# Four message-passing layers on 12,500 nodes: one unit in sixteen of layer 0 gathered by masks, its products in two column parts, and shorter stages around the loops

## The chip, the cores and the metric

The kernel runs on one core of a Trainium2 chip. The metric is device time in microseconds (us) of one launch. PE is TensorE (matmuls; PEld its weight loads), DVE VectorE, ACT ScalarE, POOL GpSimd, SP the engine that only issues DMAs.

## What is computed

Node features x (12,500 x 32) pass through four graph layers. Each layer takes h = max(layernorm(x), 0) and adds its output to x. There are 212,500 edges (src, dst), sorted by dst.

```python
L0: v = relu([h[src], h[dst], edge_attr] @ W1 + b1) @ W2 + b2      # per edge, 64 then 32 wide
    x += max(segment_max(v, dst), h)
L1: x += relu(norm_dst * segment_sum((h * norm_src)[src], dst) @ weight + bias)
L2: edge MLP with three batch norms on [h[src], edge_attr]; segment_sum to dst; node MLP (96 wide)
L3: r = rel_vec / |rel_vec|;  R = relu(w * w1 + b1) @ w2 + b2       # per edge
    msg = R, r and h[src] combined (a dot and a cross product with r); segment_sum to dst
```

## The kernel before

Edges go in units of U = 512 (TJ = 4 tiles of 128), 416 units in all (`UNITS`). A loop body holds BU = 4 units; `flow` writes bodies 0 and 1 out and loops over the rest. Each engine runs its own program in order, and the engines meet in semaphores. `staged` gives an engine the order of its steps within an iteration: a list of (step, lag), so that in iteration n the engine does step(n - lag), in the order of the list. All inputs of this case fit the `narrow` variant: the nodes of a unit lie within a window of W = 64.

**Layer 0's table** (L550-L620). The product h @ W1[32:64] is made per node in 25 groups of four blocks of 128 nodes: PE turns four blocks (L558), ACT copies them (L575), PE multiplies each block (L564), DVE copies out (L586), SP stores to DRAM.

**Layer 0's edges** (L622-L823). POOL gathers the rows h[src] with four indirect DMAs per unit (L508). PE: `turn` (L690) transposes the rows; ACT copies them to `feat`; PE `hidden` (L702) makes 64 x 512 outputs, ACT the relu, PE `outputs` (L714) makes 32 x 512. DVE's `scan` (L799) takes the running maximum over the edges of a node; PE `turn_run` (L721) turns it, ACT `copy_run` (L762) copies it, PE `window_sums` (L481) puts the last edge of each node into a window, and DVE adds this window to `acc` (L495). DVE also makes the one-hots: `nodes_by_edge` (L782), `last_edges` (L468), `sources` (L811, two instructions), the last of them for PE's `count` (L737). The orders are

```python
PE : (window_sums, 4), (turn_run, 3), (outputs, 2), (hidden, 1), (count, 1), (turn, 0)
DVE: (last_edges, 3), (scan, 2), (add, 4), (nodes_by_edge, 0), (sources, 0)
```

**Layer 1 and layer 2's first pass** gather only four units in five by DMA. The fifth comes from masked products: DVE compares a row of source codes with each of 25 group codes (`mask`, L1032, 128 x 512 in bf16), PE multiplies each mask with the node table in three bf16 pieces (`collect`, L968: 75 matmuls), DVE keeps one quarter (`choose`, L1063), PE folds it. The masks of a whole body have buffers of their own there.

**Between the loops** stand short stages, each in a block that all engines leave together: `layernorm` (L391), `store_table`, `clear_sum` (L379, zeroes the 64 used rows of `acc` before layer 2's second pass), the node MLP of layer 2 (L1676-L1753: first stage with transposes L1683 and products L1689, then three products L1724), and, ahead of layer 3, the loading and normalising of rel_vec (L1774-L1785).

**Layer 3** (L1797-L2060). Per unit, DVE runs `sum_b`, `f_by_r` (L1956: 128 x 288, the products of the gathered vectors with r), `direct`, `cross`, `dot`, `reduce`, `add`, `products` (L1983, L1987); ACT runs `spreads` (three copies, L1859-L1861), `hidden` (L1851) and `hot` (L1870 four times, L1875); PE `weights` (L1896), `window_sums` (L1909-L1912), `fold_outputs` (L1930).

## Time and profile before

| what | value |
|---|---|
| median of 3 runs | 9358.12 us (9348.29 to 9361.12) |
| the profiled execution | 9349.4 us, of which the span 9347.6 us |
| busy | PE 88%, DVE 73%, POOL 63%, ACT 25% |
| mean granted TensorE clock | 0.936 of full speed |
| layer 0's edge loop | 171 to 2344 us |
| layer 1's | 2439 to 4229 us |
| layer 2's two passes | 4370 to 6068 and 6099 to 6651 us |
| layer 3's | 6938 to 9335 us |

The shares are means over stages with different limits, so each stage is read by itself: which engine never waits there, and what the others wait for.

### The profile page before, as it was taken

What the parts mean: (1) busy time and instruction counts of PE and PEld (TensorE: products, weight loads), DVE (VectorE), ACT (ScalarE), POOL (GpSimd) and SP (SyncE); (2) the same over time, 40 slices, a digit from 0 to 9 for tenths busy, and PEclk for the clock granted to TensorE, in tenths of its full rate; (3) what the DMA queues carried; (4) which work ended last, traced back from release to release, by engine and by line L of the source; (5) the groups of instructions that cost most, each with busy time, mean ns of one, the idle gap of its engine ahead of it and who ended that gap; (6) DMA issues with size and microseconds to landing.
All of it is one profiled execution on the core that took longest, in us unless ns stands there. A gap on an engine that the chain in (4) does not pass through costs nothing. (4 is left out here: it accounts for less than half of the span.)

```text
span 9347.6 us, 186902 instructions
## 1 busy us (share of the span) xinstructions
PE 8222.4 (88%) x46089; PEld 3928.4 (42%) x46425; DVE 6785.1 (73%) x15902; ACT 2349.5 (25%) x6051; POOL 5878.0 (63%) x6028
## 2 busy tenths in 40 slices
PE   4888888888599999995999999978759999999998
PEld 3333333333344444444444444466424444444443
DVE  4666666666666666664555555588769999999998
ACT  1222222222000000000111111134334444444444
POOL 2777777777477777772777777600026666666665
PEclk9889888988799999996999999999779999999999
DMA  3322323322322222231333333433111111111112
GB/s 79 67 67 68 67 67 66 67 67 65 32 42 42 41 41 42 41 39 29 76 77 74 76 77 74 72 89 100 45 30 36 35 35 35 35 35 35 35 35 34
DMA packets 687540, 506.54 MB, mean 54 GB/s; under 512 B 377900, under 2 KB 531309, under 8 KB 687342
## 3 DMA queue, kind: packets, MB, share of 16 engines
q1 hardware_dynamic: 464430, 404.31, 16.9%
q0 software_dynamic: 192512, 99.64, 9.5%
q10 hardware_dynamic: 30528, 1.74, 0.2%
q8 instruction: 34, 0.56, 0.0%
q14 instruction: 36, 0.29, 0.0%
HBM read 436.89 MB, written 68.10 MB: 54 GB/s over the span
## 5 line engine op out<-in xcount | busy, mean ns | idle before, releaser
L1840 POOL DMA_INDIRECT rows<-h_table,idx x1664 | 1571.6, 944 | 812.2 <-issue 781.6
L508 POOL DMA_INDIRECT rows<-h_table,idx x1664 | 1643.2, 988 | 601.4 <-issue 493.4
L946 POOL DMA_INDIRECT rows<-h_table,idx x1344 | 1361.1, 1013 | 512.8 <-issue 366.7
L1321 POOL DMA_INDIRECT rows<-h_table,idx x1344 | 1279.6, 952 | 568.5 <-issue 393.9
L1337 PE MATMUL banks<-big 128*128 128x512 bf16 x6132 | 1381.1, 380 | 36.3 <-DVE big L1448 18.9
L968 PE MATMUL banks<-big 128*128 128x512 bf16 x6132 | 1385.2, 380 | 9.5 <-issue 0.4
L1896 PE MATMUL banks<-w2m,hid 128*128 128x384 f32 x3328 | 1270.2, 513 | 87.8 <-ACT hid L1851 77.0
L1337 PEld LDWEIGHTS banks<-big 128*128 128x128 bf16 x6300 | 604.3, 98 | 744.5 <-issue 54.3
L968 PEld LDWEIGHTS banks<-big 128*128 128x128 bf16 x6300 | 605.4, 99 | 703.8 <-issue 8.0
L799 DVE TENSOR_TENSOR_SCAN run<-keep,run,banks 32x512 f32<-32x512 f32 x415 | 525.5, 1266 | 481.3 <-PE banks L714 480.4
L1448 DVE TENSOR_SCALAR big<-code_row,group_code 128x512 bf16<-128x512 int16 x2100 | 658.6, 381 | 295.8 <-DMA code_row<-codes_dram 295.8
L1987 DVE TENSOR_TENSOR big<-banks,f_x 128x384 f32<-128x384 f32 x1664 | 840.9, 546 | 0.0
L1896 PEld LDWEIGHTS banks<-w2m,hid 128*128 128x128 f32 x3328 | 563.5, 189 | 586.0 <-DVE big L1987 335.2
L1032 DVE TENSOR_SCALAR big<-code_row,group_code 128x512 bf16<-128x512 int16 x2100 | 636.6, 369 | 116.8 <-DMA code_row<-codes_dram 116.2
L1983 DVE TENSOR_TENSOR big<-banks,f_d 128x512 f32<-128x512 f32 x832 | 570.3, 685 | 14.0 <-PE banks L1896 1.7
L690 PE MATMUL banks<-ident,rows 128*32 128x128 f32 x1664 | 292.5, 305 | 308.1 <-DMA rows<-h_table,idx 306.4
L1909 PE MATMUL banks<-big,h_nm 128*64 128x512 f32 x1664 | 453.1, 614 | 114.5 <-issue 66.3
L702 PE MATMUL banks<-feat,wzb 128*64 128x512 f32 x832 | 548.5, 747 | 5.7 <-issue 2.8
L1789 POOL MEMSET acc<- 32x12672 f32 x1 | 10.6, 10648 | 850.8 <-PEq L1771 850.8
L714 PE MATMUL banks<-hid,w2x 65*32 65x512 f32 x832 | 512.0, 702 | 0.0
L756 ACT ACTIVATE hid<-banks,cols 64x512 f32<-64x512 f32 x416 | 283.7, 682 | 881.8 <-PE banks L702 881.8
L1010 ACT COPY turn_rows<-banks 128x128 f32<-128x128 f32 x84 | 22.3, 265 | 1812.6 <-PE banks L977 1812.6
(258 smaller groups left out, 11820.8 us busy)
## 6 DMA issues: line engine op xcount, KB each, us to landing
rows<-h_table,idx POOLq DMA_INDIRECT x6016, 2.5
dst_b<-in_dst_row SPq DMA_DIRECT2D x416, 128.0 KB
z<-z_dram SPq DMA_DIRECT2D x416, 128.0 KB, 2.6
dist<-in_dist SPq DMA_DIRECT2D x416, 128.0 KB
feat<-in_eaT SPq DMA_DIRECT2D x752, 64.0 KB
z_dram<-z SPq DMA_DIRECT2D x336, 128.0 KB, 2.3
keep<-keep_dram SPq DMA_DIRECT2D x416, 64.0 KB
by_edge<-in_eaT SPq DMA_DIRECT2D x416, 64.0 KB, 1.8
```

The lines of the kernel that those rows point to most:

```text
L508: pool.indirect_dma_start(out=rows_of(u, j), out_offset=None, in_=table, in_offset=bass.IndirectOffsetOnAxis(ap=idx[:, u // 2, (u % 2) * T ...
L702: last = pe.matmul(ps[2][0:64, :], wzb[:, u % 2, :], feat[:, u % 2, :], start=True, stop=True)
L946: pool.indirect_dma_start(out=rows[:, u, j, :], out_offset=None, in_=h1_table, in_offset=bass.IndirectOffsetOnAxis(ap=idx[:, u // 2, (u % ...
L968: last = pe.matmul(ps[5][:, :], table[:, k, g * P:(g + 1) * P], masks[:, g, :], start=(g == 0 and k == 0), stop=(g == GROUPS - 1 and k == 2))
L1032: last = v.tensor_scalar(masks[:, g, :], code_row[:], group_code[:, g:g + 1], None, ALU.is_equal)
L1321: pool.indirect_dma_start(out=rows[:, u // 2, j, u % 2, :], out_offset=None, in_=h_table, in_offset=bass.IndirectOffsetOnAxis(ap=idx[:, u ...
L1337: last = pe.matmul(ps[4][:, :], table[:, k, g * P:(g + 1) * P], masks[:, g, :], start=(g == 0 and k == 0), stop=(g == GROUPS - 1 and k == 2))
L1448: last = v.tensor_scalar(masks[:, g, :], code_row[:], group_code[:, g:g + 1], None, ALU.is_equal)
L1840: pool.indirect_dma_start(out=rows[:, u, j, :], out_offset=None, in_=h_table, in_offset=bass.IndirectOffsetOnAxis(ap=idx[:, u // 2, (u % 2 ...
L1896: pe.matmul(ps[j][:, 0:384], hid[:, u % 2, j * P:(j + 1) * P], w2m[:], start=True, stop=True).then_inc(r_done, 1)
L1983: v.tensor_tensor(cut[:, j:j + 2, 0:256].rearrange("p j (a v) -> p j a v", v=16), banks[:, j:j + 2, 0:256].rearrange("p j (a v) -> p j a v ...
L1987: v.tensor_tensor(cut[:, j, 256:640].rearrange("p (u o v) -> p u o v", o=3, v=16), ps[j][:, 256:384].rearrange("p (u v) -> p u v", v=16).u ...
```

## The change

Layer 0's loop body now has B0 = 16 units; there are 26 bodies. In each, units 0 to 14 are gathered by DMA into five slots of rows, and unit 15 by masked products as in layer 1. In units 0 to 14 DVE makes one or two of the 25 masks (`CHUNKS0`: five units with one, ten with two) in two slots, and PE `collect`s them with three matmuls each. The code row of the next body is loaded when unit 15 comes up on SP. The 512 columns of `hidden` and `outputs` are split in two halves of 256 that stand in different column parts of the array (and, for `outputs`, in different row parts); ACT's relu then is 128 x 256; `scan` runs as two halves of 32 x 256 with `last_edges` between them; `copy_run` leaves ACT and becomes `add_bias` on DVE. `keep` now holds 0 or -1e30 and is added rather than multiplied.

Around the loops: layer 0's table takes one transpose and one matmul per group of four blocks, with the next group turned ahead; so does the first node stage of layer 2 (one transpose, four copies on ACT). `acc` is zeroed by POOL inside `layernorm`; `clear_sum` is gone. Layer 1's node product and L1689 now contract 128 rows instead of 33 and 65. rel_vec is loaded and its squares summed by POOL during layer 2's second pass, the root is taken by ACT after it, and the reciprocal (DVE) and the scaling (POOL) run beside the last node product. In layer 3, `f_by_r` leaves DVE: ACT makes it with twelve ACTIVATEs of 128 x 24 per unit, each scaled by one column of r; `direct` and `cross` change places, and `f_r` has two slots. The SP loads at the start grow by five small ones.

```diff
-        def clear_sum(rows):
...
-                def _(v):
-                    v.memset(acc[0:rows, :], 0.0)
...
+                if clear:
+                    @block.gpsimd
+                    def _(pool):
+                        for lo, hi in clear:
+                            pool.memset(acc[lo:hi, :], 0.0)
...
-                        if g >= 2:
-                            pe.wait_ge(copied, g - 1)
-                        for j in range(n):
-                            last = pe.transpose(ps[g % 2][0:D, j * P:(j + 1) * P], h_nm[:, 4 * g + j, :], ident[:])
-                        last.then_inc(turned, 1)
+                        if g + 1 < NG:
+                            turn(g + 1)
...
-                        for j in range(n):
-                            last = pe.matmul(ps[2 + g % 2][:, j * 64:(j + 1) * 64], hT[:, g % 2, j * P:(j + 1) * P],
-                                             wb[:], start=True, stop=True)
-                        last.then_inc(prod, 1)
+                        pe.matmul(ps[2 + g % 2][:, 0:n * 64], hT[0:n * D, g % 2, :],
+                                  wb4[0:n * D, 0:n, :].rearrange("p j f -> p (j f)"), start=True, stop=True).then_inc(prod, 1)
...
+                            if u == B0 - 1:
+                                sp.wait_ge(masked, (B0 - 1) * (i + 1))
+                                sp.sem_inc(sp_go, 1)
+                                load_code(i + 1)
...
+                        def collect(i, u):
+                            if u == B0 - 1:
+                                return
+                            if u == 0 and not (isinstance(i, int) and i == 0):
+                                pe.wait_ge(chose, i)
+                            pe.wait_ge(masked, (B0 - 1) * i + u + 1)
+                            for n, g in enumerate(CHUNKS0[u]):
+                                for k in range(3):
+                                    last = pe.matmul(ps[7][:, :], table[:, k, g * P:(g + 1) * P], masks[:, u % 2, n, :],
+                                                     start=(g == 0 and k == 0), stop=(g == GROUPS - 1 and k == 2))
+                            last.then_inc(collected, 1)
...
+                            for h in range(2):
+                                o, e = ps[2][h * 64:(h + 1) * 64, 0:U // 2], slice(h * U // 2, (h + 1) * U // 2)
+                                if narrow:
+                                    last = pe.matmul(o, wzb[:, u % 2, :], feat[:, u % 2, e], start=True, stop=True)
...
+                            pe.sem_inc(pe_go, 1)
+                            for h in range(2):
+                                last = pe.matmul(ps[3][h * D:(h + 1) * D, 0:U // 2], w2x[h * 64:(h + 1) * 64, :],
+                                                 hid[h * 64:(h + 1) * 64, u % 2, :], start=True, stop=True)
+                            last.then_inc(v_done, 1)
...
-                        unit, drain = staged(((window_sums, 4), (turn_run, 3), (outputs, 2), (hidden, 1), (count, 1),
-                                              (turn, 0)))
-                        flow(pe, unit, tail=drain)
+                        unit, drain = staged(((window_sums, 4), (turn_run, 3), (collect, 0), (outputs, 2), (hidden, 1),
+                                              (count, 1), (turn, 0)), bu=B0)
...
-                    def copy_run(i, u):
-                        wait_units(a, run_turned, i, u)
-                        wait_units(a, summed, i, u, 2)
-                        a.copy(runT[:, u % 2].rearrange("p j f -> p (j f)"), ps[4][:, 0:TJ * D]).then_inc(run_copied, 1)
...
+                    step = Chain(v, sem("table_step"))
+                    step(v.memset(table[:, :, NB * D:GROUPS * P], 0.0))
+                    for lo in (0, NB // 2):
+                        part = slice(lo, lo + NB // 2)
+                        for k in range(3):
+                            cut = table[:, k, lo * D:(lo + NB // 2) * D].rearrange("p (c f) -> p c f", f=D)
+                            left = h_nm[:, part, :] if k == 0 else rest
+                            step(v.tensor_copy(cut, left))
+                            if k < 2:
+                                step(v.tensor_tensor(rest, left, cut, ALU.subtract))
+                    v.sem_inc(table_ready, 1)
...
+                        def mask(i, u):
+                            if u == B0 - 1:
+                                return
+                            if u >= 2:
+                                v.wait_ge(collected, (B0 - 1) * i + u - 1)
+                            elif not (isinstance(i, int) and i == 0):
+                                v.wait_ge(collected, (B0 - 1) * i)
+                            v.wait_ge(code_in, 16 * (i + 1))
+                            for n, g in enumerate(CHUNKS0[u]):
+                                last = v.tensor_scalar(masks[:, u % 2, n, :], code_row[:], group_code[:, g:g + 1], None, ALU.is_equal)
+                            last.then_inc(masked, 1)
...
+                        def scan(i, u, h):
...
+                                v.wait_ge(ran, (i * B0 + u) * 2 + h)
+                            e = slice(h * U // 2, (h + 1) * U // 2)
+                            carry = run[:, (u + 1) % 2, U - 1:U] if h == 0 else run[:, u % 2, U // 2 - 1:U // 2]
+                            v.tensor_tensor_scan(run[:, u % 2, e], keep[:, u % 2, e], ps[3][h * D:(h + 1) * D, 0:U // 2],
+                                                 0.0 if start else carry, ALU.add, ALU.max).then_inc(ran, 1)
+                        def add_bias(i, u):
+                            wait_units(v, run_turned, i, u, bu=B0)
+                            wait_units(v, summed, i, u, 2, bu=B0)
+                            v.tensor_tensor(runT[:, u % 2], ps[4][:, 0:TJ * D].rearrange("p (j f) -> p j f", f=D),
+                                            b2_row[:].unsqueeze(1).broadcast_to([P, TJ, D]), ALU.add).then_inc(run_copied, 1)
...
-                        unit, drain = staged(((last_edges, 3), (scan, 2), (add, 4), (nodes_by_edge, 0), (sources, 0)))
...
+                        unit, drain = staged(((mask, 0), (choose, 0), (add_bias, 3), (lambda i, u: scan(i, u, 0), 2), (last_edges, 3),
+                                              (lambda i, u: scan(i, u, 1), 2), (add, 4), (nodes_by_edge, 0), (sources, 0)), bu=B0)
...
-        clear_sum(64)
...
+                    step = Chain(pool, rel_step)
+                    pool.wait_ge(rel_in, 16)
+                    step(pool.tensor_tensor(r3_sq, r3, r3, ALU.mult))
+                    step(pool.tensor_tensor(n2, r3_sq[:, :, 0], r3_sq[:, :, 1], ALU.add))
+                    step(pool.tensor_tensor(n2, n2, r3_sq[:, :, 2], ALU.add))
                 @block.tensor
...
-                        for j in range(min(4, NB - 4 * g)):
-                            last = pe.transpose(ps[g % 2][0:D, j * P:(j + 1) * P], h_nm[:, 4 * g + j, :], ident[:])
-                        last.then_inc(turned, 1)
+                        n = min(4, NB - 4 * g)
+                        pe.transpose(ps[g % 2][0:n * D, 0:P], h_nm[:, 4 * g:4 * g + n, :].rearrange("p c f -> p (c f)"),
+                                     ident[:]).then_inc(turned, 1)
...
-                            pe.matmul(ps[2 + g % 2][0:64, 0:CH], m1w[2][:], acc[0:65, g * CH:(g + 1) * CH],
+                            pe.matmul(ps[2 + g % 2][0:64, 0:CH], m1w[2][:], acc[:, g * CH:(g + 1) * CH],
...
+                        for j in range(min(4, NB - 4 * g)):
+                            last = a.copy(big[64:96, (g * 4 + j) * P:(g * 4 + j + 1) * P], ps[g % 2][j * D:(j + 1) * D, 0:P])
...
+                        @block.gpsimd
+                        def _(pool):
+                            for h in range(2):
+                                e = slice(h * NT // 2, (h + 1) * NT // 2)
+                                pool.wait_ge(inverted, h + 1)
+                                pool.tensor_tensor(r3[:, e, :], r3[:, e, :],
+                                                   length[:, e].unsqueeze(2).broadcast_to([P, NT // 2, 3]), ALU.mult)
                     @block.vector
                     def _(v):
                         if k == 2:
+                            for h in range(2):
+                                e = slice(h * NT // 2, (h + 1) * NT // 2)
+                                v.reciprocal(length[:, e], length[:, e]).then_inc(inverted, 1)
...
-                    v.tensor_reduce(n2, sq, AX_X, ALU.add).then_inc(summed, 1)
-                    v.wait_ge(rooted, 1)
-                    step(v.reciprocal(n2, root))
-                    step(v.tensor_tensor(r3, r3, n2.unsqueeze(2).broadcast_to([P, NT, 3]), ALU.mult))
-                @block.gpsimd
-                def _(pool):
-                    pool.memset(acc[0:D, :], 0.0)
...
+                        wait_units(a, dot_done, i, u, 2)
+                        wait_units(a, x_done, i, u, 2)
+                        for j in range(TJ):
+                            for k in range(3):
+                                a.activation(f_r[:, u % 2, j, :, k], rows[:, u, j, 8:32], ACT.Copy,
+                                             scale=r3[:, bass.ds((i * BU + u) * TJ + j, 1), k])
+                        a.copy(r[:, u % 2], r3[:, bass.ds((i * BU + u) * TJ, TJ), :]).then_inc(f_r_done, 1)
                         a.copy(f_d[:, u % 2, :, 0:8], rows[:, u, :, 0:8])
-                        a.copy(f_x[:, u % 2, :, :, 0:8], rows[:, u, :, 8:32].rearrange("p j (v o) -> p j o v", o=3))
-                        a.copy(r[:, u % 2], r3[:, bass.ds((i * BU + u) * TJ, TJ), :]).then_inc(spread, 1)
+                        a.copy(f_x[:, u % 2, :, :, 0:8], rows[:, u, :, 8:32].rearrange("p j (v o) -> p j o v", o=3)).then_inc(spread, 1)
...
-                        def f_by_r(i, u):
...
-                            v.tensor_tensor(f_r[:].rearrange("p j v (o k) -> p j (v o) k", k=3),
-                                            rows[:, u, :, 8:32].unsqueeze(3).broadcast_to([P, TJ, 24, 3]),
-                                            r[:, u % 2].unsqueeze(2).broadcast_to([P, TJ, 24, 3]), ALU.mult).then_inc(f_r_done, 1)
...
-                            unit, drain = staged(((sum_b, 1), (f_by_r, 0), (direct, 1), (cross, 0), (dot, 0),
+                            unit, drain = staged(((sum_b, 1), (cross, 0), (direct, 1), (dot, 0),
```

## Rows read from the trace of the kernel before

**Rows 1.** Busy time by stage: length, PE, PEld, DVE, ACT, POOL, clock, DMA, GB/s.
```profile
171.00:2344.00 2173.00, 1838.43 (x9984) 752.64 (x9984) 1419.23 (x2499) 632.87 (x1248) 1643.22 (x1664) 0.86 0.30 66
...
6678.00:6751.00 73.00, 70.23 (x148) 17.72 (x148) 31.68 (x51) 14.09 (x25) 0.00 (x0) 0.50 0.00 0
6938.00:9335.00 2397.00, 2264.18 (x10914) 968.16 (x10914) 2329.90 (x5832) 1134.96 (x3744) 1571.58 (x1664) 0.99 0.17 35
```
**Rows 2.** Groups by line, layer 0's gathers: busy us, mean ns, idle before.
```profile
L508 POOL DMA_INDIRECT rows<-h_table,idx x1664 | 1643.2, 988 | 601.4 <-issue 493.4 <-DMA idx<-in_src_t 104.0 <-PE banks L690 4.0
```
**Rows 3.** Timeline of layer 0's loop: start us, length us, engine, line.
```profile
1015.59 1.04 PE L714 MATMUL banks<-hid,w2x 65*32 65x512 f32 x2
...
1016.68 1.27 DVE L799 TENSOR_TENSOR_SCAN run<-keep,run,banks 32x512 f32<-32x512 f32 x1 [1.54 <-PE banks L714]
...
1017.87 0.18 DVE L495 TENSOR_TENSOR acc<-acc,banks 32x64 f32 x1
...
1018.51 0.49 DVE L782 TENSOR_SCALAR feat<-dst_b,node_of 64x512 f32<-64x512 int32 x1 [0.45 <-DMA dst_b<-in_dst_row]
...
1019.03 0.69 DVE L811 TENSOR_TENSOR sh<-iota_b,big 128x512 bf16<-128x512 bf16 x1
...
1020.11 0.42 DVE L468 TENSOR_TENSOR ohl<-iota,by_edge 128x256 f32<-128x256 f32 x1
...
1020.45 1.26 DVE L799 TENSOR_TENSOR_SCAN run<-keep,run,banks 32x512 f32<-32x512 f32 x1
```
**Rows 4.** Timeline of layer 1's loop: code load, masks, choose, collect.
```profile
3000.05 0.35 SPq L898 DMA_DIRECT2D code_row<-codes_dram  x1
...
3003.09 1.97 DVE L1032 TENSOR_SCALAR big<-code_row,group_code 128x512 bf16<-128x512 int16 x6 [1.31 <-DMA code_row<-codes_dram]
...
3029.47 0.75 DVE L1063 SCALAR_TENSOR_TENSOR chosen<-quarter_row,quarter_of,banks 128x512 f32<-128x512 int16 x1 [2.77 <-PE banks L968]
...
3041.00 8.59 PE L968 MATMUL banks<-big 128*128 128x512 bf16 x39
```
**Rows 5.** Timeline: first and last of the seven instructions that cut layer 1's table.
```profile
2425.89 0.14 DVE L1016 MEMSET big<- 128x96 uint32 x1 [26.73 <-PEq L852]
...
2438.53 0.17 DVE L1023 MEMSET turn_rows<- 128x132 f32 x1
```
**Rows 6.** Timeline of layer 3: four matmul instructions in two column parts.
```profile
7604.04 1.09 PE L1912 MATMUL banks<-big,h_nm 128*64 128x512 f32 x4
```
**Rows 7.** Timeline of layer 0's table: one group of 25, and the next group's transposes.
```profile
147.14 1.96 PE L564 MATMUL banks<-wb,hT 32*128 32x64 f32 x8 [0.66 <-ACT hT L575]
149.03 1.03 PE L558 MATMUL banks<-ident,h_nm 128*32 128x128 f32 x4
```
**Rows 8.** Timeline of the short stages: clearing, last node product, rel_vec.
```profile
6088.06 10.62 DVE L379 MEMSET acc<- 64x12672 f32 x1 [3.21 <-issue]
...
6829.21 23.61 PE L1724 MATMUL banks<-big,m2w 96*32 96x500 f32 x50 [0.98 <-PEq L1155]
...
6897.85 0.35 SPq L1774 DMA_DIRECT2D by_edge<-in_rel_t  x1
...
6906.90 5.41 DVE L1781 TENSOR_TENSOR big<-by_edge 128x5040 f32<-128x5040 f32 x1 [20.65 <-DMA by_edge<-in_rel_t]
...
6919.41 10.65 DVE L1784 RECIPROCAL big<-big 128x1680 f32<-128x1680 f32 x1 [1.67 <-ACT big L1794]
...
6935.97 0.81 SPq L517 DMA_DIRECT2D idx<-in_src_t  x2
```
**Rows 9.** Layer 3: the group of L1956, and ACT's timeline.
```profile
L1956 DVE TENSOR_TENSOR f_r<-rows,r 128x288 f32<-128x288 f32 x416 | 186.6, 448 | 6.6 <-ACT r L1861 6.6
...
7608.97 0.20 ACT L1861 COPY r<-by_edge 128x12 f32 x1
7609.08 0.81 ACT L1851 ACTIVATE hid<-dist,cols 64x512 f32<-64x512 f32 x1
...
7609.79 1.05 ACT L1870 ACTIVATE h_nm<-iota,dst_rel 128x64 f32<-128x64 f32 x4
```

More of the change, by code:

```diff
@@ L766, in _ @@
[L766 to L769 removed]
+                        wait_units(a, z_done, i, u, bu=B0)
+                        wait_units(a, v_done, i, u, 2, bu=B0)
+                        a.activation(hid[:, u % 2, :], ps[2][:, 0:U // 2], ACT.Relu,
+                                     bias=cols[:, 0:1]).then_inc(hid_done, 1)
@@ new lines, in load @@
+                    def load(i, q):
+                        a.dma_start(idx[:, q, :], A["src_t"][:, bass.ds((i * B0 + q * SLOTS0) * TJ, SLOTS0 * TJ)]
+                                    ).then_inc(idx_in[q], 16)
+                    def indices(i, u):
+                        if u < B0 - 1 and u % SLOTS0 == SLOTS0 - 1:
+                            for k in range(SLOTS0):
+                                a.wait_ge(gathered[k], 16 * TJ * (i * ((B0 - 1) // SLOTS0) + u // SLOTS0 + 1))
+                            load(i + 1, u // SLOTS0)
@@ L771, in _ @@
+                    unit, drain = staged(((relu, 1), (copies, 0), (indices, 0)), bu=B0)
+                    for q in range(3):
+                        load(0, q)
+                    flow(a, unit, tail=drain, bu=B0, bodies=BODIES0)
+                    for q in range(3):
+                        a.wait_ge(idx_in[q], 16 * (BODIES0 + 1))
                 @block.vector
                 def _(v):
-                    v.memset(hid[64:65, :, :], 1.0).then_inc(set_up, 1)
                     v.tensor_copy(wzb[0:64, :, :], wz[:].unsqueeze(1).broadcast_to([64, 2, 64])).then_inc(set_up, 1)
-                    def program(narrow):
+                    step = Chain(v, sem("table_step"))
@@ L1648, in _ @@
                     pe.matmul(ps[6][0:64, 0:1], by_feature[:], column[:], start=True, stop=True).then_inc(joined, 1)
+                @block.scalar
+                def _(a):
+                    a.activation(length[:], n2, ACT.Sqrt).then_inc(rooted, 1)
                 @block.vector
```

307 lines of the change are left out of this document (169 added, 138 removed).

## The prediction, made before the changed kernel was run

> **What bounds the kernel now.** I read the busy times by stage first [rows 1], then the groups by line of layer 0, then the timelines of single units. Four loops make up nearly all of the span, and each has its own limit. In layer 0's loop PE is busy 85%, DVE 65%, ACT 29%. POOL seems busy 76%, but its idle time is the fixed gap called "issue" between one gather and the next: (1643.2 + 493.4) / 1664 = 1.284 us per gather [rows 2], 5.14 us per unit, so 416 units need 2137 us of a stage of 2173. POOL's gathers bound layer 0; all the others wait for them. DVE's own work, from start to start, is 1.19 (scan) + 0.18 (add) + 0.52 (nodes) + 1.08 (sources) + 0.34 (last edges) = 3.31 us per unit [rows 3], so it has 1.9 us to spare. In layer 3 (2397 / 416 = 5.76 us per unit) DVE is busy 2329.9 / 416 = 5.60 us, PE 5.44, ACT 2.73 [rows 1]: DVE bounds, PE is close behind.
>
> **Layer 0's loop, the large term.** With gathers for 15 units in 16 POOL needs 60 x 1.284 = 77.0 us per body of 16, against 82.2: if POOL stayed the bound, 26 x 5.1 = 134 us would be won. What must be asked is what follows POOL. The new orders tie DVE and PE into one ring per iteration. On PE collect(n) stands ahead of outputs(n-2) and waits for mask(n). On DVE mask(n) comes after everything of iteration n-1, and scan(n-2) waits for outputs(n-2). So neither runs while the other does: scans, add, nodes, sources, masks, then collect and outputs, then the scans again. Only add_bias runs beside collect. Before, the ring was scan, turn_run, outputs: 1.3 + 0.5 + 1.1, under 3 us, and the masks of layer 1 have buffers for a whole body and no scan behind them.
>
> Its length, from starts [rows 3]: a half scan has no row; proportional it would be 0.60, with a fixed 0.15 us in each 0.75; I take 0.66. DVE: 0.66 + 0.34 + 0.66 + 0.18 + 0.52 + 1.08 = 3.44. Six masks took 1.97 us, 0.33 each [rows 4]. A collect matmul takes 8.59 / 39 = 0.22, so 0.66 per mask. Outputs took 1.09 from its start to the scan's [rows 3], 0.98 of it two instructions of 512 columns. Four instructions of 512 columns in two column parts took 1.09 [rows 6], no more than two of them one behind the other, so the parts do run side by side and the halved outputs cost 0.49 + 0.11 = 0.60; if the row parts kept them apart, 1.09. Handoffs, estimated from the 0.05 between outputs and scan: 0.15. The ring: 3.44 + 0.60 + 0.15 = 4.19, plus 0.99 per mask: 5.18 in five iterations, 6.17 in ten, together 87.6 us. In the sixteenth there is no mask; DVE does 3.44 + 0.75 (choose [rows 4]) + 0.27 (add_bias, an estimate: 128 columns between the 0.18 of 64 and the 0.42 of 256 [rows 3]) = 4.46. Then mask 0 needs the next code row, which SP issues some 0.4 us after that iteration's second scan and which took 3.04 us to arrive [rows 4]; DVE is there after 0.18 + 0.52 + 1.08 = 1.78: 1.7 us of waiting. A body: 93.8 us at the full clock. The 2173 hold some 23 us of ramp at both ends, which stay, so I compare with 82.7 (the gathers' 82.2 and a little waiting): +11.1, and +289 us.
>
> TensorE's clock adds to that, as PE now stands in the ring. The loop had 0.86 granted [rows 1], 28% of the time at 1.2 GHz. There collect takes twice as long, outputs 0.5 more: 4.69 + 1.65 per mask, a body of 118 us. At a mean of 0.86 the body is 1 / (0.72/93.8 + 0.28/118) = 99.4 (+434), at 1.00 it is +289. Layer 3, with dense full-width products, had 0.99 [rows 1], and the collects are such; I take 0.93: 96.6, **+361 us**. Cutting the table ahead of the loop took 2438.53 - 2425.89 = 12.6 us in layer 1 [rows 5]; here 5 us of it lie beside the first gathers: **+8**. The larger `add_bias` and the relu now of 128 rows are in the sum or off it; 5 more small loads and one more pass over `keep` at the start: +3, bound 0 to 5.
>
> **The short stages.** Layer 0's table: per group the trace has 1.03 of transposes, 1.96 of products and 0.6 of waiting for ACT's copy (88 us for 25 groups) [rows 7]. New: one transpose, 0.26, and one product of 256 columns. In layer 2's node stage, at 0.50, a group of four transposes and 500 columns keeps PE busy for 70.23 / 25 = 2.81 us [rows 1], less 1.03 is 1.78, so 256 columns are 0.91; with the turn ahead the copy is hidden. 1.2 with 0.2 for handoffs, for 3.58: -54 (at the full clock 0.9: -65; if 0.6 of waiting stays, -40). Layer 2's node stage loses three transposes of 0.26 in each of 25 groups; ACT's four copies, about 1 us, fit beside the product: -18; if contracting 128 rows lets the clock rise, DVE's 31.68 us [rows 1] bound and it is -38. Layer 1's node product keeps its columns: 0. clear_sum: 10.62 plus the block's 3.2 ahead [rows 8]: -12. It moves under a layernorm, which is longer; layer 1's two memsets are 21.3 by the same row, about as long as theirs, +1. rel_vec: from 6897.85 to 6935.97, -38 [rows 8]. Its parts go where? The load stands on SP ahead of the first loads of layer 2's second pass, and it took 9 us, to 6906.90: +6. POOL's squares run beside DVE, 0 to +5. The reciprocal, 10.65, lies beside the last node product of 23.61 us [rows 8]; if POOL's scaling ran 8 us per half, it would still end there. Sum: -54 - 18 - 12 + 1 - 38 + 6 + 3 = **-112**, range -145 to -85.
>
> **Layer 3.** DVE loses 0.448 us per unit [rows 9], 0.37 from start to start, as an instruction overlaps the next by 0.08 (scan: 1.27 long, 1.19 apart [rows 3]). Period 5.76 - 0.37 = 5.39; PE's 5.44 busy includes waits for DVE's products within a run, 8 instructions of 384 columns. ACT gets twelve instructions. The nearest rows: the copy of 12 elements, 0.11 from its start to the next; Abs of 64 elements with a pointer operand, four in 1.05, 0.26 each [rows 9]. 24 elements with a pointer: 0.20 taken. ACT: 2.73 + 2.4 = 5.1, between 4.05 and 5.85: under DVE's new period, and at the upper end above the old one. I take -0.31 per unit, **-130**; bounds -155 and +40. The Trainium skill ("ScalarE: Activation LUTs", Rules for kernel authors) says to multiply on VectorE, and budgets about 0.3 us for each ACTIVATE with a pointer operand. This case's trace has Abs 0.26 apart; by the page's figure, as an estimate, ACT would need 2.73 + 3.8 = 6.6 us, and layer 3 would grow by some 340 us.
>
> **Sum** against the execution profiled: 9349.4 + 361 + 8 + 3 - 112 - 130 = 9479. The median of three is 9 us higher, which a measurement of this kernel cannot tell from no change (0.2%, 19 us, is about what it can). Forecast **9480 us**.
>
> **Rivals.** (a) The ring doesn't bind, POOL still does: 9349 - 134 + 8 + 3 - 112 - 130 = 8984. For it: POOL has set the pace in every unit [rows 2] and DVE and PE are each busy under 5 us; against it: the order of waits. This is the one on the other side; it decides if the ring is below 4.8 us, that is if masks could be made ahead of the scans. (b) The ring binds, but at the short end: clock 1.00, table and node stage at the full clock, ACT far below DVE: 9349 + 289 + 8 - 145 - 155 = 9346, and lower only with a ring shorter than its parts. (c) ACT becomes the bound of layer 3: an instruction of f_by_r takes its 0.20 of length and 0.11 of issue [rows 9], because consecutive ones don't overlap where each takes its scale from a computed address. ACT 6.45, layer 3 +0.7 per unit, +290 for -130: 9900. Against it: Abs has a computed address too [rows 9]. (d) The column parts of outputs don't run side by side: +0.49 in fifteen iterations of sixteen, +190: 9670.
>
> **How the numbers follow.** Forecast 0.62, (a) 0.12, (b) and below it 0.08, (c) 0.08, (d) 0.10. The forecast's own range, by its clock bounds (-72, +73) and those of layer 3 and the short stages, is 9370 to 9640. Leaving out (a) and (c) gives 9310 to 9680 for eight in ten. Slower by over 0.2%: nearly all of the forecast, (c), (d): 0.79. Faster: (a) and more than half of (b), below 9331: 0.17. Within: 0.04.
>
> **What the changed profile would show.** Layer 0's loop of some 2530 us; POOL's gathers there waiting for `turned` rather than issue; DVE waiting for outputs before each first scan (about 1.7 us per iteration), PE waiting for masks before collect; a wait for code_row once per body. Half scans of 0.7 us, outputs' four instructions spanning 0.6. Layer 3: period 5.4 to 5.5, ACT busy near 5.1 us per unit, its waits for msg gone. No rel_vec stage. Wrong would be me if masks run an iteration ahead of the scan, if the half scans cost the same as whole ones (+0.6 each, slower still), or if ACT is the engine that never waits in layer 3.

## The result and the profile after

The changed kernel takes 9844.24 us (median of 4 runs, 9841.17 to 9849.59) against 9358.81 us beside it: a ratio of 1.0522, 95% interval 1.0503 to 1.0540. It is slower, as forecast, but by 485 us and not by 121; 9844 lies 164 us above the top of the range. The profiled execution has a span of 9843.1 us, 495.5 more than before.

I compared stage by stage, each from its first row to the first row of the next, because a changed stage shifts all that follow.

| stage | before | after | difference | forecast |
|---|---|---|---|---|
| start and layer 0's table | 0 to 171 | 0 to 104 | -67 | -51 |
| layer 0's loop | 171 to 2344 | 104 to 3026 | +749 | +369 |
| layer 0's sums, layernorm, table of layer 1 | 94.5 | 102.9 | +8 | +1 |
| layer 1's loop and its node stage | 1932.2 | 1934.8 | +3 | 0 |
| layer 2, first pass | 1683.5 | 1683.6 | 0 | 0 |
| between layer 2's passes | 49.2 | 39.3 | -10 | -6 |
| layer 2, second pass | 547.0 | 557.8 | +11 | +3 |
| node stage of layer 2, rel_vec | 288.1 | 219.8 | -68 | -56 |
| layer 3 to the end | 2409.1 | 2278.7 | -130 | -130 |

So layer 0's loop is 380 us above its forecast, and all the rest together some 15 us better than its own: that is the miss of 364 us.

The busy times by stage, after (columns as in [rows 1], which holds those of before): layer 0's loop, a layernorm with its clearing, layer 3.

```profile
104.00:3026.00 2922.00, 1969.23 (x13546) 895.34 (x13546) 1864.37 (x4017) 435.92 (x832) 1518.50 (x1560) 0.87 0.22 52
3039.00:3068.00 29.00, 0.00 (x0) 0.00 (x0) 27.39 (x10) 0.57 (x2) 21.30 (x2) 0.50 0.00 0
...
7565.00:9830.00 2265.00, 2181.65 (x10914) 969.50 (x10914) 2172.85 (x5414) 2146.74 (x8736) 1570.44 (x1664) 0.99 0.18 37
```

In layer 0's loop no engine is busy for even 70%: PE 67%, DVE 64%, POOL 52%. A loop in which nobody is full is set by a ring of waits. The groups by line name its members (busy us, mean ns, idle before and its releaser): POOL, which waited for `turned` for 4.0 us in all before [rows 2], now waits 933.8 us for it (L738).

```profile
L714 POOL DMA_INDIRECT rows<-h_table,idx x1560 | 1518.5, 973 | 1373.0 <-PE banks L738 933.8 <-issue 414.9 <-DMA idx<-in_src_t 24.4
```

The waits of layer 0's loop (us in total, times, longest) say the same from the other side: DVE's first half scan waits for outputs (L778), and PE's collect (L750) for the mask (L868).

```profile
POOL rows L714 <- PE banks L738: 933.8, 328, 11.2
DVE run L907 <- PE banks L778: 906.3, 389, 4.1
...
PE banks L750 <- DVE big L868: 554.9, 358, 28.7
```

One iteration with two masks at the full clock, from first half scan to first half scan, first on DVE and then on PE. These rows answer to [rows 3].

```profile
1463.57 0.73 DVE L907 TENSOR_TENSOR_SCAN run<-keep,run,banks 32x256 f32<-32x256 f32 x1 [2.02 <-PE banks L778]
1464.23 0.39 DVE L478 TENSOR_TENSOR ohl<-iota,by_edge 128x256 f32<-128x256 f32 x1
1464.65 0.74 DVE L907 TENSOR_TENSOR_SCAN run<-keep,run,banks 32x256 f32<-32x256 f32 x1
1465.42 0.21 DVE L505 TENSOR_TENSOR acc<-acc,banks 32x64 f32 x1
1465.66 0.49 DVE L887 TENSOR_SCALAR feat<-dst_b,node_of 64x512 f32<-64x512 int32 x1
1466.18 0.69 DVE L924 TENSOR_TENSOR sh<-iota_b,big 128x512 bf16<-128x512 bf16 x1
...
1467.29 0.80 DVE L868 TENSOR_SCALAR big<-code_row,group_code 128x512 bf16<-128x512 int16 x2
...
1470.30 0.74 DVE L907 TENSOR_TENSOR_SCAN run<-keep,run,banks 32x256 f32<-32x256 f32 x1 [2.02 <-PE banks L778]
```

```profile
1466.31 0.43 PE L787 MATMUL banks<-ident,run 32*128 32x32 f32 x4
1468.14 1.47 PE L750 MATMUL banks<-big 128*128 128x512 bf16 x6 [1.40 <-DVE big L868]
1469.54 0.62 PE L778 MATMUL banks<-hid,w2x 64*32 64x256 f32 x4
...
1480.70 2.74 PE L750 MATMUL banks<-big 128*128 128x512 bf16 x6 [1.39 <-issue]
1483.38 0.85 PE L778 MATMUL banks<-hid,w2x 64*32 64x256 f32 x4
```

These rows show the ring. DVE needs 3.72 us from the scan to the masks, the masks end 0.80 later at 1468.09, 0.05 later PE starts the six collects (1.40 to the next start), then outputs (four instructions in 0.62), and 0.14 after them the scan: 6.73 us. The last two rows are the same pieces two iterations later, at half the clock: 2.74 for the collect. Counted over the loop's timeline, the 258 iterations with two masks have a median of 6.74 us, and 106 of them take 7.7 or more; those with one mask have a median of 5.84, and the first after a change of the code row about 10.2; the 28 without a mask take 4.58.

### The profile page after: what moved, and what is told of

It reads as the page before. It is cut to its first block and busy times, and to the rows that moved or that the text cites. A ratio compares the mean times of both kernels' runs of the same rounds, so it can differ in the third digit from the quotient of the medians.

```text
span 9843.1 us, 205741 instructions
## 1 busy us (share of the span) xinstructions
PE 8208.1 (83%) x49695; PEld 4023.4 (41%) x49695; DVE 7059.7 (72%) x17003; ACT 3167.8 (32%) x10700; POOL 5810.8 (59%) x5932
## 5 line engine op out<-in xcount | busy, mean ns | idle before, releaser
L714 POOL DMA_INDIRECT rows<-h_table,idx x1560 | 1518.5, 973 | 1373.0 <-PE banks L738 933.8
L1957 POOL DMA_INDIRECT rows<-h_table,idx x1664 | 1571.0, 944 | 684.0 <-issue 528.3
L1059 POOL DMA_INDIRECT rows<-h_table,idx x1344 | 1357.9, 1010 | 467.2 <-issue 369.4
L1434 POOL DMA_INDIRECT rows<-h_table,idx x1344 | 1282.8, 954 | 468.7 <-issue 391.3
L1450 PE MATMUL banks<-big 128*128 128x512 bf16 x6300 | 1403.6, 380 | 18.5 <-DVE big L1561 18.5
L1081 PE MATMUL banks<-big 128*128 128x512 bf16 x6300 | 1406.6, 380 | 0.0
L907 DVE TENSOR_TENSOR_SCAN run<-keep,run,banks 32x256 f32<-32x256 f32 x831 | 610.9, 735 | 915.9 <-PE banks L778 902.2
L2019 PE MATMUL banks<-w2m,hid 128*128 128x384 f32 x3328 | 1194.1, 502 | 50.1 <-ACT hid L1968 45.8
L750 PE MATMUL banks<-big 128*128 128x512 bf16 x1950 | 642.6, 473 | 596.0 <-DVE big L868 554.9
L1980 ACT ACTIVATE f_r<-rows,by_edge 128x24 f32<-128x24 f32 x4992 | 1074.1, 313 | 71.8 <-DVE f_d L2086 57.6
L822 ACT ACTIVATE hid<-banks,cols 128x256 f32<-128x256 f32 x416 | 197.1, 474 | 2305.5 <-PE banks L765 2138.6
L1450 PEld LDWEIGHTS banks<-big 128*128 128x128 bf16 x6300 | 603.3, 98 | 744.5 <-issue 53.1
L1081 PEld LDWEIGHTS banks<-big 128*128 128x128 bf16 x6300 | 604.0, 99 | 703.0 <-issue 5.3
L2019 PEld LDWEIGHTS banks<-w2m,hid 128*128 128x128 f32 x3328 | 586.9, 190 | 440.7 <-DVE big L2103 111.9
L491 PE MATMUL banks<-ohl,runT 128*32 128x64 f32 x3328 | 261.0, 223 | 365.1 <-DVE acc L505 327.3
L750 PEld LDWEIGHTS banks<-big 128*128 128x128 bf16 x1950 | 183.7, 111 | 844.0 <-DVE big L868 591.1
```

The lines of the kernel that those rows point to most:

```text
L714: pool.indirect_dma_start(out=rows[:, u % SLOTS0, j, :], out_offset=None, in_=h_table, in_offset=bass.IndirectOffsetOnAxis(ap=idx[:, u // ...
L750: last = pe.matmul(ps[7][:, :], table[:, k, g * P:(g + 1) * P], masks[:, u % 2, n, :], start=(g == 0 and k == 0), stop=(g == GROUPS - 1 an ...
L1059: pool.indirect_dma_start(out=rows[:, u, j, :], out_offset=None, in_=h1_table, in_offset=bass.IndirectOffsetOnAxis(ap=idx[:, u // 2, (u % ...
L1081: last = pe.matmul(ps[5][:, :], table[:, k, g * P:(g + 1) * P], masks[:, g, :], start=(g == 0 and k == 0), stop=(g == GROUPS - 1 and k == 2))
L1434: pool.indirect_dma_start(out=rows[:, u // 2, j, u % 2, :], out_offset=None, in_=h_table, in_offset=bass.IndirectOffsetOnAxis(ap=idx[:, u ...
L1450: last = pe.matmul(ps[4][:, :], table[:, k, g * P:(g + 1) * P], masks[:, g, :], start=(g == 0 and k == 0), stop=(g == GROUPS - 1 and k == 2))
```

## The experiments

All were run on the same chip as runs of the kernel before, and the ratios are to those. Where it helps, the length of layer 0's loop is given, from its start to the first row of the stage behind it.

**1. Collect at the end of PE's order.**

```diff
-PE: (window_sums, 4), (turn_run, 3), (collect, 0), (outputs, 2), (hidden, 1), (count, 1), (turn, 0)
+PE: (window_sums, 4), (turn_run, 3), (outputs, 2), (hidden, 1), (count, 1), (turn, 0), (collect, 0)
```

> The changed kernel with one stage moved in PE's order of layer 0: collect stands behind turn, at the end of the iteration, instead of ahead of outputs. Theory of the ring (collect waits for the mask, outputs stands behind collect, the scan waits for outputs, the next mask stands behind the scan): outputs no longer waits for the mask, so masks and scans run beside collect; the gathers bound again, or DVE, busy 4.48 us per unit: layer 0's loop 2030 to 2200 us instead of 2922, the run 8950 to 9120. Rival, the added work itself (39 masks on DVE, 117 products on PE, contention) makes the loop long whatever the order: above 9600. TensorE's granted clock in the loop: nearer to 1.00 than the 0.87 of the changed kernel if PE's waits are shorter.

Measured: 9108.54 us, ratio 0.9733 (0.9716 to 0.9749); loop 2172 us, granted clock 0.95. One entry moved in a list is worth 736 us. The work is the same, so the rival "added work" is out and the ring is shown. But the loop is only as short as before the change (2173), though it has 104 gathers fewer: something else binds at 5.0 us per unit. Its waits in a stretch of 400 us:

```profile
DVE feat L887 <- DMA dst_b<-in_dst_row: 40.6, 62, 1.2
...
SPq L682 <- DVE run L907: 140.0, 77, 3.6
```

DVE waits for `dst_b` 62 times in some 80 iterations, and SP, which issues that load, stands in a wait for the scan (the load of keep). Experiment 6 takes that up.

**2. Mask at the end of DVE's iteration, collect one later.**

```diff
-DVE: (mask, 0), (choose, 0), (add_bias, 3), (scan 0, 2), ... (sources, 0)       PE: ... (collect, 0) ...
+DVE: (add_bias, 3), (scan 0, 2), ... (sources, 0), (choose, 0), (mask, 0)       PE: ... (collect, 1) ...
```

> The changed kernel with PE's order left as it is but collect one iteration later, and on DVE mask and choose moved to the end of the iteration: a mask is made an iteration before the collect that reads it. Ring theory: the same gain as from collect at the end, 8950 to 9150, since the wait and not the place in PE's order is what costs; the once-a-body wait for the code row goes too. Rival, PE's order costs by itself, because collect still stands ahead of outputs (0.7 to 1.4 us per iteration that the scan waits): loop about 5.6 us per unit, 2330, the run near 9250. Rival, the added work: above 9600.

Measured: 9883.99 us, ratio 1.0561 (1.0544 to 1.0579); loop 2959. The first two expectations missed. The time lies in the range of the third, the added work, but experiment 1 does the same work in 9109 us, so that is not the cause. The fault was in the experiment: a mask at the end of iteration n and one at the start of n + 1 stand at the same place in DVE's program. Relative to its collect and to the scan nothing had moved. It tells that the lag alone is worth nothing.

**3. No masks and no collects.** DVE's mask and PE's collect do nothing but pass their semaphores on, and `chosen` comes from the quarter row alone; the sixteenth unit's source rows are left out.

> The changed kernel without the 39 masks and 117 products per body (the sixteenth unit's source rows are then wrong; 15 units in 16 are gathered, half scans and column parts stay). Ring theory: without masks the ring is 3.7 to 3.8 of DVE's pieces, 0.6 outputs and 0.2 of handoffs, 4.5 us, less than the 4.81 of the gathers: POOL bounds, loop 2010 to 2080 us, the run 8930 to 9000. Rival, the ring's own half scans and column parts are what costs: loop above 2300, above 9220. Rival, the masks cost only what they are busy (0.26 ms on DVE): 9580.

Measured: 9008.71 us, ratio 0.9629 (0.9612 to 0.9645); loop 2087, 7 us above the expected range. Half scans and column parts alone do not make a long ring. (The granted clock in this loop was 0.79, lower than the changed kernel's 0.87, so a low clock alone does not make a long loop either.) The masks cost 2922 - 2087 = 835 us in the changed kernel, though DVE is busy with them for only 259 us and PE, at mixed clocks, for some 640.

**4. Needless products in PE's waits.**

```diff
+def fill(n):
+    for _ in range(n):
+        pe.matmul(ps[3][64:P, 0:256], ident[:, 64:P], h_nm[:, 0:8, :], start=True, stop=True)
 turn:      last.then_inc(turned, 1)
+           fill(1)
 turn_run:  last.then_inc(run_turned, 1)
+           fill(2)
```

> The changed kernel with three needless products of 256 columns per unit on PE, two behind turn_run and one behind turn, where PE waits 1.4 and 1.0 us; nobody reads them. In the changed kernel 0.87 is granted in layer 0, and in some 40% of the iterations the collect runs at half the clock (2.7 us for six products instead of 1.4). Theory of the clock: the clock falls because PE waits; with the waits filled the grant is above 0.95, those iterations fall from 8.2 us to 6.7, the loop loses 100 to 200 us: 9640 to 9740. Rival, the fall has nothing to do with the waits: the grant stays at 0.85 to 0.89 and the run is 9830 to 10000, since the filling delays collect where it runs slowly.

Measured: 9685.94 us, ratio 1.0353 (1.0336 to 1.0370); loop 2756. A kernel with more work on PE is 158 us faster. PE waits 235 us for masks instead of 555 (the filling moved into these waits), and 0.97 is granted in the loop:

```profile
104.00:2860.00 2756.00, 2324.17 (x15783) 1110.31 (x15990) 1871.93 (x4016) 435.81 (x832) 1504.23 (x1560) 0.97 0.22 55
```

Its iterations with two masks have the median 6.74 again, but none takes over 7.25, where the changed kernel has 106 at 7.7 or more. So the clock falls because PE waits. That it costs because PE's collects and outputs lie in the ring is read from the rows above (2.74 for the collect instead of 1.40) and from experiments 3 and 10, where PE is not in the ring that sets the pace.

**5. Mask right behind the second half scan, collect one later.**

```diff
-DVE: (mask, 0), (choose, 0), (add_bias, 3), (scan 0, 2), (last_edges, 3), (scan 1, 2), (add, 4), ...
+DVE: (choose, 0), (add_bias, 3), (scan 0, 2), (last_edges, 3), (scan 1, 2), (mask, 0), (add, 4), ...
```

and PE's `collect` with lag 1, at its old place.

> Putting the mask at the end of an iteration and the collect one later changed nothing (9884 us): the end of one iteration and the start of the next are the same moment, so the mask was no earlier against its collect. Here PE's order is again that of the changed kernel with collect one iteration later, but DVE makes the mask right behind the second half scan, ahead of add, nodes_by_edge and sources. Ring theory: these three (1.6 us at least) now lie beside the collect, and the scan finds outputs done or nearly: 9100 to 9200, though collect stands ahead of outputs. Rival, collect ahead of outputs costs by its place in PE's order: the last run's time, above 9500.

Measured: 9344.33 us, ratio 0.9984 (0.9974 to 0.9994); loop 2413. Between the two expectations: of the 736 us that the end of PE's order gives, this gives 500. The timeline shows the rest:

```profile
1504.36 0.74 DVE L907 TENSOR_TENSOR_SCAN run<-keep,run,banks 32x256 f32<-32x256 f32 x1
1505.02 0.58 DVE L868 TENSOR_SCALAR big<-code_row,group_code 128x512 bf16<-128x512 int16 x2
1505.63 0.21 DVE L505 TENSOR_TENSOR acc<-acc,banks 32x64 f32 x1
1505.87 0.49 DVE L887 TENSOR_SCALAR feat<-dst_b,node_of 64x512 f32<-64x512 int32 x1
...
1509.05 0.73 DVE L907 TENSOR_TENSOR_SCAN run<-keep,run,banks 32x256 f32<-32x256 f32 x1 [1.29 <-PE banks L778]
```

```profile
1505.99 0.61 PE L491 MATMUL banks<-ohl,runT 128*32 128x64 f32 x8 [1.55 <-DVE acc L505]
1506.53 0.43 PE L787 MATMUL banks<-ident,run 32*128 32x32 f32 x4
1507.11 1.24 PE L750 MATMUL banks<-big 128*128 128x512 bf16 x5 [0.16 <-issue]
1508.29 0.62 PE L778 MATMUL banks<-hid,w2x 64*32 64x256 f32 x4
```

(The record of one of the six collects is missing from this trace.)

PE's iteration begins with window_sums, which waits for `add` on DVE, now behind the mask; then come turn_run, collect and outputs, and the scan waits for them. The mask is early, but the collect still stands between a wait for DVE and the product that DVE waits for: 5.78 us with two masks, 4.87 with one. Both the wait and the place in the queue cost.

**6. Collect last, and the load of keep one unit later on SP.**

```diff
 unit n on SP: feat(n), window(n), dst_b(n)
-              wait for the second scan of n - 2, keep(n)
+              wait for the second scan of n - 3, keep(n - 1)
```

with the edit of experiment 1.

> The kernel with collect at the end of PE's iteration (9109 us, layer 0's loop 2172) and one more move, on SP: the load of keep, which waits for the second scan of two units before, is issued one unit later, behind the loads of the next unit, so that dst_b no longer stands in SP's queue behind that wait. There DVE waited for dst_b in most iterations and SP for the scan. Theory: that queue is the second ring and set 5.0 us per unit; without it the gathers' 77 us per body bound, plus the 2.5 us per body for the code row: loop 2060 to 2110, run 8990 to 9050. Rival: DVE's own work is the limit at 5.0 us per unit, or the loads are only slow and not late: 9090 to 9120.

Measured: 9010.16 us, ratio 0.9623 (0.9607 to 0.9639); loop 2078, 94 us less than in experiment 1. The second ring is shown: scan, SP's wait, the loads queued behind it, nodes_by_edge. The gathers bound now; their idle time is nearly all "issue":

```profile
L717 POOL DMA_INDIRECT rows<-h_table,idx x1560 | 1577.1, 1011 | 499.1 <-issue 470.9
```

That is (1577.1 + 470.9) / 1560 = 1.31 us per gather, 2048 us in all.

**7. The changed kernel with layer 0's loop of before.**

> Everything of the changed kernel but layer 0's loop, which is that of the kernel before (whole scans, one product for outputs, 416 gathered units, keep as a factor). Layer 0's loop 2173 us as before. If the traces' stage differences add up, 9843 - 749 = 9094, between 9080 and 9110, so the short stages and layer 3 together give 0.25 ms and the whole loss is layer 0's. Rival: the later stages differ in the changed kernel because of what layer 0 left behind (clock, queues), and the sum does not add up: outside 9060 to 9130.

Measured: 9105.95 us, ratio 0.9728 (0.9712 to 0.9744), inside the narrower expectation of 9080 to 9110. The differences of the two traces add up, and the short stages and layer 3 are worth some 250 us of gain by themselves (253 by the table of stages, 257 between the two medians here).

**8. The kernel before with layer 3's step alone** (`f_by_r` on ACT, two slots of `f_r`).

> The kernel before with layer 3's part of the change alone: ACT makes f_by_r in twelve ACTIVATE instructions per unit and DVE has none. The trace of the changed kernel has 0.215 us from one to the next, ACT busy 5.16 us of a period of 5.445. Theory, the step is worth what it frees on DVE: 9358 - 130 = 9228, between 9215 and 9240. Rival: part of layer 3's 130 us came from elsewhere in the change: above 9260.

Measured: 9215.13 us, ratio 0.9844 (0.9828 to 0.9860): between -131 and -161 us by the interval, and 9347.6 - 9216.6 = 131 between the two profiled spans. It is at the edge of the expected range and far from the rival's 9260: the 130 us are layer 3's own gain.

**9. Experiment 6 with two more edits:** SP issues the code row ahead of the loads of unit 15, and ACT clears `acc` in layernorm instead of POOL.

```diff
-                            pool.memset(acc[lo:hi, :], 0.0)
+                    for lo, hi in clear:          # on ACT, ahead of its square root
+                        a.activation(acc[lo:hi, :], ident[lo:hi, 0:1].broadcast_to([hi - lo, ACC]), ACT.Copy, scale=0.0)
```

> The kernel with collect last and keep late (9010 us) and two more edits. SP issues the next code row ahead of the loads of unit 15, one unit sooner: the first mask iteration of a body, still 6 to 7.5 us against 4.4 for the others, gets shorter; but the gathers (1.31 us each there, 1560 of them, 2047 of a loop of 2078) already bind in most units, so 10 to 25 us at most. And layernorm's clearing of acc is done by ACT, ahead of its square root, instead of POOL's memsets: theory, POOL's memset beside DVE is what held DVE's 98-column subtraction for 7.22 us instead of 0.21 in layer 1's layernorm, so that instruction falls back to 0.2 and the stage by 7 us. Rival: the memset's writing to memory is what is slow, then ACT's writing delays DVE in the same way. Together 8975 to 9000; rival, nothing: 9010.

Measured: 8994.08 us, ratio 0.9607 (0.9591 to 0.9623), the lowest time of all, though its interval and that of experiment 6 overlap (0.9607 to 0.9639), so what each edit gave is read from the traces. The loop ends 2.6 us sooner than in experiment 6, so the code row gave nearly nothing. The clearing is the clear finding. DVE's operation on 128 x 98 elements in the four layernorms, first in the changed kernel, then here:

```profile
L400 DVE TENSOR_SCALAR big<-big x4: 213/7224/7225, 54.4 to 7526.0; 128x98 f32<-128x98 f32 x4
```

```profile
L400 DVE TENSOR_SCALAR big<-big x4: 211/212/214, 54.2 to 6683.7; 128x98 f32<-128x98 f32 x4
```

(minimum, median and maximum in ns). Three times 7.0 us came back. In the layernorm with two clearings ACT comes to its square root late, and DVE waits for that, so 14 us are left:

```profile
2192.47 21.53 ACT L413 ACTIVATE acc<-ident 64x12672 f32<-64x12672 f32 x2 [25.76 <-PEq L431]
...
2214.33 0.77 DVE L406 RECIPROCAL big<-big 128x98 f32<-128x98 f32 x1 [7.55 <-ACT big L415]
```

**10. The kernel before with the same needless products.**

> The kernel before with the same three needless products per unit on PE as in the filler run, at the same places. In layer 0's loop 0.86 is granted and POOL's gathers bind. Theory: the clock costs only where PE stands in the ring that sets the pace; here it doesn't, so the grant rises above 0.93 and the time stays within 20 us of 9359. Rival: half-clocked PE costs in any loop, the run falls by 50 us or more. Third: the filling makes PE (4.4 us busy per unit, some 5.4 with it) the bound: slower by over 50 us.

Measured: 9373.5 us, ratio 1.0014 (1.0004 to 1.0023). The granted clock in layer 0's loop rose from 0.86 to 1.00 and PE was busy 2170 of 2179 us:

```profile
171.00:2350.00 2179.00, 2169.76 (x12455) 940.70 (x12456) 1424.60 (x2492) 632.69 (x1247) 1647.18 (x1664) 1.00 0.28 66
```

The same products on PE gave 158 us in the changed kernel and nothing here (13 us slower), where POOL binds: it waits 508 us for its own issue and 5 for PE. In these two kernels the clock was worth something only where the pace hangs on PE. PE is full here, so a gain below the old length could not have shown; that the gathers bound it before is read from POOL's waits [rows 2].

## Why the prediction was right in direction and wrong in size

**The ring was right.** "The new orders tie DVE and PE into one ring per iteration": experiments 1, 3 and 5 show it, and the rivals (a) and (d) are out. Outputs' column parts do run side by side (four instructions in 0.62 us; 0.60 was taken). The iteration without a mask was 4.46 forecast and 4.58 measured, in part by luck: in the one that starts at 1441.78, DVE takes 3.69 us up to `choose` where 3.44 was taken, and 0.86 from there to the scan where 1.02 was. A second mask was to cost 0.99 us and cost 0.90.

**The step that failed is the sum of the ring's pieces.** At the full clock an iteration takes 6.74 us for 6.17, and 5.84 for 5.18. For two masks, piece by piece: from the scan to the masks 3.72 us instead of 3.44, +0.28 (from one start to the next 0.66, 0.42, 0.77, 0.24 and 0.52, then 1.11 for `sources`, where 0.66, 0.34, 0.66, 0.18, 0.52 and 1.08 were taken); two masks 0.80 instead of 0.66, +0.14, since the last instruction of a chain counts with its length and not with the 0.33 by which masks follow one another; six collects 1.40 instead of 1.32, +0.08; outputs 0.62 instead of 0.60, +0.02; the two handoffs 0.05 + 0.14 instead of 0.15, +0.04. Together 0.56. Some 0.6 us, in 15 iterations of 26 bodies, are 234 us. The first 0.28 is not the ring's doing: in experiment 3, without masks, the first four starts lie as far apart (0.66, 0.42, 0.77, 0.24). No row had half scans, and the spacings around them were taken too small. The other 0.28 is an error of method: I took starts from stretches in which these pieces overlapped others, and a ring pays the last piece of each chain and each handoff in full.

**The code row's term was also too small.** "1.7 us of waiting" per body; the first mask iteration takes 10.2 us, and in experiment 4 still 9.9. In the one shown here DVE stands 1.10 us for `dst_b` ahead of nodes_by_edge and 2.48 before the mask, and PE 4.63 before its collect:

```profile
1449.49 0.49 DVE L887 TENSOR_SCALAR feat<-dst_b,node_of 64x512 f32<-64x512 int32 x1 [1.10 <-DMA dst_b<-in_dst_row]
...
1453.66 0.35 DVE L868 TENSOR_SCALAR big<-code_row,group_code 128x512 bf16<-128x512 int16 x1 [2.48 <-issue]
...
1454.07 1.46 PE L750 MATMUL banks<-big 128*128 128x512 bf16 x3 [4.63 <-DVE big L868]
...
1456.86 0.73 DVE L907 TENSOR_TENSOR_SCAN run<-keep,run,banks 32x256 f32<-32x256 f32 x1 [2.65 <-PE banks L778]
```

SP issued the code row at 1448.99, behind keep, and the mask began 4.67 us later. Against 5.84 the iteration loses 4.4 us, 2.7 more than forecast: 70 us. Not all of it is waiting for loads. From the scan to the mask it is 7.0 us (median) instead of 3.7, so 3.3 where 1.7 was forecast: 42 us. The other 28 are the clock's: behind its long wait PE runs at half the clock, the three collects take 1.39 to the next start and outputs 1.40 to the scan, where the next iteration with one mask (collects from 1474.62) has 0.75 and 0.76. Experiment 4 did not cure this: outputs take 1.40 there too (median).

**The clock's term.** "I take 0.93": the trace has 0.87. The direction of the reasoning, PE in the ring and so paying for its clock, is what experiments 4 and 10 show together, but I let the collects raise the grant as in layer 3, and here PE stands 1.0 us for window_sums and 1.4 us for the mask in an iteration with two masks at the full clock. With the grant at 0.97 the loop is 2756 us, so the clock costs at least 166 us where 72 were in the sum (361 - 289): +94. And 2756 against the 2470 of the sum at the full clock (2173 + 289 + 8) is +286, of which the 234 and 70 above are the parts, 304 by their own count. Together 380.

**The short stages** gave -123 instead of -109, with two errors of opposite sign. Better than forecast: layer 0's table (25 groups in 17.3 us instead of 86.4, at the full clock; 54 us were forecast, 69 came) and layer 2's node stage:

```profile
L1816 PE MATMUL banks<-ident,h_nm x25: 300/329/477, 7372.8 to 7405.3; 128*128 128x128 f32 x24, 128*64 128x128 f32 x1
```

33 us instead of 71, near the -38 of the stated bound "if contracting 128 rows lets the clock rise": the grant there was 0.91 instead of 0.50. Worse than forecast: whatever was put on POOL beside DVE. "+1" for the memsets was 7.0 us in each of three layernorms, and the stage with the squares, "0 to +5", grew by 11:

```profile
6790.79 4.21 DVE L1728 TENSOR_TENSOR oh<-iota,dst_rel 128x512 f32<-128x512 f32 x1
...
6794.53 3.45 POOL L1657 TENSOR_TENSOR big<-big 128x1680 f32<-128x1680 f32 x1
...
6795.53 3.01 DVE L1728 TENSOR_TENSOR oh<-iota,dst_rel 128x512 f32<-128x512 f32 x1
...
6798.46 4.67 DVE L1753 TENSOR_TENSOR big<-big,z_sq 128x512 f32<-128x512 f32 x1
```

The same L1728 takes 0.67 us at 6803.78, when POOL is done. The memset was tested (experiment 9); the squares were read from the timeline alone. The Trainium skill ("SBUF — State Buffer", SBUF: two separate sides) says that VectorE and GpSimd share one pair of ports as an exclusive lock, held for a whole instruction, which a VectorE operation needs if it reads one tensor through both ports, or if it has two SBUF inputs while GpSimd's operation also reads SBUF. The traces agree in these cases: beside POOL's memset, which reads nothing, L400 with one tensor waits (7.22 us) and L401 with two keeps its 3.43 us; beside POOL's multiplication and additions (L1656 to L1658) operations with two SBUF tensors wait (3.01 to 4.67 us for 0.67), and L1742, one of whose two inputs is a PSUM bank, keeps its 0.68. That rule speaks against this part of the change, and the prediction missed it.

**Layer 3** came as forecast: -130, period 5.445 us, ACT busy 2146.74 / 416 = 5.16 us per unit (5.1 forecast):

```profile
8504.87 2.58 ACT L1980 ACTIVATE f_r<-rows,by_edge 128x24 f32<-128x24 f32 x12 [0.26 <-DVE f_d L2086]
```

Twelve in 2.58, 0.215 from one to the next (0.20 taken), though one lasts 0.31 (the group's mean is 313 ns). So rival (c), whose price was length and issue added up, is out. The estimate of some +340 us that the prediction made from the Trainium skill's 0.3 us ("ScalarE: Activation LUTs", Rules for kernel authors) took a length for a spacing; another section of the same page (What ACT_TABLE_LOAD costs) says that ACTIVATEs one behind the other overlap by about 93 ns, and the trace agrees: 313 long, 215 apart. Its advice to multiply on VectorE did not hold where VectorE was the bound: experiment 8 gained 1.6% by moving the product off it.

**The range** failed by construction. Its upper end allowed the clock its +73 but gave the pieces of the ring no uncertainty at all, though ten of them were summed and none had been seen in such a chain.

## What to carry to other kernels

Where two engines' orders close a ring, one place in a list decides more than all the work in it: ask of each new step what stands behind it in its engine's queue and who waits for that, and put steps that nobody waits for soon at the end. Summing a ring, take each piece with its full length and each handoff by itself, give every piece a margin, and count TensorE's clock as part of the ring's length when its matmuls lie in it. After one ring is cut look for the next (here SP's queue, a load that waits and the loads behind it), and then stop when the fixed-rate engine binds.

## What the runs showed of the hardware

- TensorE's grant in layer 0's loop rose when its waits were filled: products that nobody needs raised it from 0.87 to 0.97 in the changed kernel (-158 us) and from 0.86 to 1.00 in the kernel before (+13 us).
- Contracting 128 rows in one matmul, where four or two narrower ones stood, went with a grant of 0.91 instead of 0.50 in layer 2's node stage, though PE was busy 70.23 of 73 us there before, so its waits do not explain the 0.50. Nor do the narrow products alone: layer 0's table had them too and 1.00 granted before the change. The cause was not tested.
- POOL's memset held one of DVE's operations of 0.21 us for 7.22 us, three times in three: in the last layernorm L400 starts at 7526.04 and ends at 7533.26, the memset that started at 7522.54 and takes 10.65 ends at 7533.19. ACT's clearing of the same memory held none of them (0.21 us in all four, experiment 9). DVE's L401 beside a memset kept its 3.43 us, as in layer 1's layernorm, whose two memsets run from 3039.02 to 3060.36.

```profile
7522.54 10.65 POOL L419 MEMSET acc<- 32x12672 f32 x1 [20.82 <-POOLq L155]
...
7526.04 7.22 DVE L400 TENSOR_SCALAR big<-big 128x98 f32<-128x98 f32 x1
```

```profile
3039.02 21.34 POOL L419 MEMSET acc<- 64x12672 f32 x2 [64.55 <-POOLq L435]
...
3049.77 3.43 DVE L401 TENSOR_TENSOR big<-x_nm,big 128x3136 f32<-128x3136 f32 x1
```
